# Expert results summed by adding gathers in four chains, two batches at a time, and normalized in pairs

**Profile.** How to read it: one execution, slowest core, us unless ns; L and a number is a source line. 1 busy time by engine, 2 the same in 40 slices (tenths; PEclk the granted TensorE clock), 3 DMA queues, 4 the chain that set the end, 5 groups by cost and what they waited for, 6 DMA issues and landing times. The chain is left out here.

```text
span 939.9 us, 19421 instructions
## 1 busy us (share of the span) xinstructions
PE 794.2 (84%) x5733; PEld 616.9 (66%) x5734; DVE 554.0 (59%) x1870; ACT 423.6 (45%) x1033; POOL 333.5 (35%) x506
## 2 busy tenths in 40 slices
PE   6999999867678898999902769999999999999992
PEld 4788887525567777877401335678788766888882
DVE  3676778694234444445222756788878835555554
ACT  4777777103344454444100313347777854332231
POOL 1121222305545556555477642210100144433430
PEclk9999999879979999999955969999999999999997
DMA  7000000033999999999333200111111023645401
GB/s 258 2 2 2 1 2 24 29 119 114 321 318 331 331 327 338 306 275 276 110 104 90 84 26 8 29 39 36 34 31 37 18 85 67 154 123 116 100 0 46
DMA packets 73034, 110.77 MB, mean 118 GB/s; under 512 B 17328, under 2 KB 45804, under 8 KB 72798
## 3 DMA queue, kind: packets, MB, share of 16 engines
q1 hardware_dynamic: 63482, 90.46, 32.2%
q0 software_dynamic: 9456, 19.15, 7.1%
HBM read 95.51 MB, written 19.57 MB: 122 GB/s over the span
## 5 line engine op out<-in xcount | busy, mean ns | idle before, releaser
L2454 POOL DMA_INDIRECT held<-token_rows,f x127 | 127.1, 1000 | 130.6 <-issue 93.3
L2314 POOL TENSOR_SCALAR newton<-agg 128x1 f32<-128x1 f32 x32 | 7.1, 223 | 288.1 <-DVE agg L1727 288.0
L1661 ACT ACTIVATE held<-ps 128x256 f32<-128x256 f32 x127 | 48.8, 384 | 114.5 <-DMA slot_rows<-held 104.7
L1159 PE MATMUL ps<-shared 128*128 128x512 f32 x408 | 100.4, 395 | 0.0
L1159 PEld LDWEIGHTS ps<-shared 128*128 128x128 f32 x408 | 77.1, 190 | 17.9 <-issue 1.5
L1912 DVE COPY f<-ps 96x128 f32<-96x128 f32 x127 | 36.4, 287 | 69.0 <-PE ps L1221 69.0
L1212 PE MATMUL ps<-wraw,e 128*128 128x192 f32 x256 | 56.5, 345 | 22.6 <-issue 22.2
L2465 POOL DMA_INDIRECT held<-slot_rows,sidx x64 | 62.8, 980 | 34.2 <-issue 18.8
L1904 DVE SCALAR_TENSOR_TENSOR e<-e,held,ps 128x96 f32<-128x96 f32 x127 | 39.4, 310 | 58.4 <-ACT e L1654 57.5
L1647 ACT ACTIVATE e<-ps 128x256 f32<-128x256 f32 x127 | 48.0, 378 | 39.2 <-PE ps L1202 39.1
L1212 PE MATMUL ps<-held,e 128*128 128x192 f32 x252 | 53.6, 335 | 9.4 <-issue 9.3
(11 more groups left out here) (282 smaller groups left out, 2079.7 us busy)
## 6 DMA issues: line engine op xcount, KB each, us to landing
wraw<-in_C_w SPq DMA_DIRECT2D x64, 320.0 KB
held<-in_C_w SPq DMA_DIRECT2D x63, 320.0 KB
slot_rows<-held SPq DMA_DIRECT2D x127, 128.0 KB
kbd<-combine_F SPq DMA_DIRECT2D x15, 512.0 KB
wraw<-in_F_w SPq DMA_DIRECT2D x17, 384.0 KB
kbd<-kbd SPq DMA_DIRECT2D x96, 32.0 KB, 1.9
held<-token_rows,f POOLq DMA_INDIRECT x127
kT<-kbd SPq DMA_DIRECT2D x48, 32.0 KB, 1.9
```

What stands on the lines that cost most here:

```text
L1159: mm = pe.matmul(GU[t][s], w[u][:, (c * 2 + s) * P:(c * 2 + s + 1) * P], xx[:, c, t * HALF:(t + 1) * HALF], start=(i == 0), stop=(i == 5))
L1661: act.activation(yst[i % NY], ps[:, 6 + i % 2, 0:D], ACT.Copy).then_inc(S("S_y"), 1)
L2454: pool.indirect_dma_start(xg[i % NX], None, token_rows, bass.IndirectOffsetOnAxis(tidx[:, i:i + 1], 0), bounds_check=T - 1, oob_is_err=False)\
```

**Timings so far.**

| | us |
|---|---|
| median of 3 runs | 946.84 (943.12 to 949.96) |
| the profiled execution | 941.76, span 939.9 |
| busy TensorE, VectorE, ScalarE, GpSimd | 794.2, 554.0, 423.6, 333.5 |

**Computes.**

```python
def _layernorm(x, axis=-1, eps=1e-05):
    m = jnp.mean(x, axis=axis, keepdims=True)
    v = jnp.var(x, axis=axis, keepdims=True)
    return (x - m) / jnp.sqrt(v + eps)
...
        probs = jax.nn.softmax(logits.astype(jnp.float32), axis=-1)
        routing_weights, selected_experts = lax.top_k(probs, K)
...
        def body(acc, ws):
            wgu, wd, we = ws
            gu = x @ wgu
            gate, up = jnp.split(gu, 2, axis=-1)
            act = jax.nn.silu(gate) * up
            out = act @ wd
            return (acc + we[:, None] * out, None)
...
    x = _layernorm(x + _L0_ffn_ref(x, L0_ffn_gate_weight, L0_ffn_gate_up_weights, L0_ffn_down_weights), axis=-1)
    x = _layernorm(x + _L1_attn_ref(x, L1_attn_Wq, L1_attn_bq, L1_attn_Wk, L1_attn_bk, L1_attn_Wv, L1_attn_bv, L1_attn_Wg, L1_attn_bg, L1_attn_Wo, L1_attn_bo), axis=-1)
```

**Patch.** The two buffers `fin` go. The 8 gathers of a batch form two chains of four: one adds its rows onto `X[:, b]` while the DMA lands, the other writes its first rows into `rest[b]` and adds three more onto them. Two batches are gathered together, so four chains are open at once, and each gather waits for the one before it in its chain. VectorE adds `rest` and `X` with one addition a batch, and computes mean, variance and reciprocal root of two batches by itself, from a bit-shifted seed and three Newton steps. ScalarE normalizes the pair, TensorE transposes each batch within the turn before its projection. The first pair is done ahead of linear attention, the others in turns 1, 3 and 5. The preparation of the bias rows moves from GpSimd, after its last token gather, into VectorE's loop over the tiles, and three DMAs of constants for the next attention move to later turns. GpSimd goes on to linear attention's own roots only when all 64 gathers have landed.

```diff
--- before.py
+++ after.py
@@ -233,7 +235,8 @@
         picked, wcol = hold(2, E0), hold(1, NX)[0]
         top_slot, tile_f, lane_f, tile_x = hold(4, E0)
         endc = hold(1, 1)[0]
-        fin = [held1[:, u * TOP0 * D:(u + 1) * TOP0 * D] for u in range(2)]
+        rest = [held1[:, b * D:(b + 1) * D] for b in range(B)]
+        SUM = {"sums": 1, "stats": 2, "agg": 3, "v": 4, "bits": 5, "seed": 6, "half": 7, "rstd": 16, "shift": 17}
         hot = [held2[:, u * 1024:(u + 1) * 1024].bitcast(F16) for u in range(2)]
         lane_hot = [x[:, 0:1024] for x in hot]
...
             return 0 if k < NW else 16 * len(loads[f"A{k - NW}"])
+
+        def summed(b, what):
+
+            return TABLES + SUM["shift"] * (b // 2) + SUM.get(what, what)
 
...
@@ -786,15 +791,16 @@
                                            tile_position=(0, 64 * r), skip_group_check=True)
                 mm.then_inc(S("D_gmps"), 1)
 
-            def expert_x_T(b0):
-
-                pe.wait_ge(S("xt"), nb("C", b0 + 1))
-                for b in (b0, b0 + 1):
-                    pe.wait_ge(S("xn"), nb("C", b + 1))
-                    for c in range(C):
-                        at_ = (b % 2) * D + c * P
-                        mm = pe.transpose(ps[:, 2, at_:at_ + P], X[:, b, c * P:(c + 1) * P], ident[:, :])
-                    mm.then_inc(S("xtr"), 1)
+            def expert_x_T(b):
+
+                pe.wait_ge(S("S_xn"), b + 1)
+                if b > 0:
+                    pe.wait_ge(S("S_xt"), NT + b)
+                if b > 1:
+                    pe.wait_ge(S("D_qf"), b - 1)
+                for c in range(C):
+                    mm = pe.transpose(ps[:, 2, D + c * P:D + (c + 1) * P], X[:, b, c * P:(c + 1) * P], ident[:, :])
+                mm.then_inc(S("S_xtr"), 1)
 
             def numerators(b):
...
@@ -1031,8 +1037,8 @@
                 mm.then_inc(S("E_otr"), 1)
 
             loaded(pe, "D")
-            pe.wait_ge(S("xt"), nb("C", 5))
-            pe.wait_ge(S("brow"), 2)
+            pe.wait_ge(S("brow"), 3)
+            expert_x_T(0)
             for t in range(B + 1):
                 if at(t - 2) is not None:
                     numerators(t - 2)
@@ -1043,20 +1049,17 @@
                 if t == B - 1:
                     loaded(pe, "E")
                     queries(0)
-                if t == 4:
-                    expert_x_T(4)
                 if at(t) is not None:
-                    if t == 4:
-                        pe.wait_ge(S("xt"), nb("C", 7))
+                    pe.wait_ge(S("S_xt"), NT + t + 1)
                     project(t)
                 else:
                     keys_values(0)
-                if t == 4:
-                    expert_x_T(6)
                 if at(t - 1) is not None:
                     sums(t - 1)
                 if at(t - 3) is not None:
                     linear_project(t - 3)
+                if at(t + 1) is not None:
+                    expert_x_T(t + 1)
             for t in range(B + 1, 2 * B + 2):
                 dn, do, dx = at(t - 2), at(t - 3), LATE.get(t, ())
@@ -1238,15 +1241,7 @@
                     h_T(s - 1)
                 if s >= 2:
                     down(s - 2)
-            for b in range(4):
-                pe_keep_pace(pe, 0, 20)
-            for b in range(4):
-                pe.wait_ge(S("xn"), nb("C", b + 1))
-                if b == 0:
-                    pe.wait_ge(S("S_y"), NT)
-                for c in range(C):
-                    mm = pe.transpose(ps[:, 2 * c, b * P:(b + 1) * P], X[:, b, c * P:(c + 1) * P], ident[:, :])
-                mm.then_inc(S("xtr"), 1)
+            pe_keep_pace(pe, 0, 60)
 
         def pe_moe(pe, L):
@@ -1452,12 +1447,18 @@
                 act.activation(qfT[:, :, :].rearrange("p c q -> p (c q)"), ps[:, 2, 0:D], ACT.Copy)\
                    .then_inc(S("D_qf"), 1)
 
+            def two_normalized(p):
+
+                act.wait_ge(S("S_tables"), summed(2 * p, "shift"))
+                for b in (2 * p, 2 * p + 1):
+                    act.activation(X[:, b, :], rest[b], ACT.Identity, bias=minus_mean[:, b:b + 1],
+                                   scale=rstd8[:, b:b + 1]).then_inc(S("S_xn"), 1)
+
             def expert_x(b):
 
-                act.wait_ge(S("xtr"), nb("C", b + 2))
-                act.activation(XT[:, :, b * P:(b + 2) * P].rearrange("p c (n q) -> p c n q", n=2),
-                               ps[:, 2, :].rearrange("p (n c q) -> p c n q", c=C, n=2), ACT.Copy)\
-                   .then_inc(S("xt"), 2)
+                act.wait_ge(S("S_xtr"), NT + b + 1)
+                act.activation(XT[:, :, tok(b)], ps[:, 2, D:2 * D].rearrange("p (c q) -> p c q", c=C), ACT.Copy)\
+                   .then_inc(S("S_xt"), 1)
 
             def linear_out_T(b):
...
@@ -1557,19 +1559,19 @@
                 if t == B - 1:
                     loaded(act, "E")
                     high_queries(0)
-                if t == 4:
-                    expert_x(4)
+                if at(t) is not None:
+                    expert_x(t)
                 if at(t) is not None:
                     gates(t)
                 else:
                     high_keys(0)
                     values_copy(0)
-                if t == 4:
-                    expert_x(6)
                 if at(t - 1) is not None:
                     features(t - 1)
                 if at(t) is not None:
                     exponentials(t)
+                if t in (1, 3, 5):
+                    two_normalized((t + 1) // 2)
             for t in range(B + 1, 2 * B + 2):
                 do, dx = at(t - 3), LATE.get(t, ())
@@ -1669,9 +1671,7 @@
                     gate(s)
                 if s >= 2:
                     y_copy(s - 2)
-            act.wait_ge(S("xtr"), nb("C", 4))
-            for c in range(C):
-                act.activation(XT[:, c, 0:HALF], ps[:, 2 * c, :], ACT.Copy).then_inc(S("xt"), 2)
+            act.sem_inc(S("xt"), B)
 
         def act_moe(act, L):
@@ -1911,6 +1911,14 @@
                     dve.wait_ge(S("S_down"), i - 1)
                 dve.tensor_copy(hT2[i % 2][0:I0, :], ps[0:I0, 4 + i % 2, 0:P]).then_inc(S("S_ht"), 1)
 
+            def biases():
+
+                loaded(dve, "D")
+                dve.tensor_copy(rows96, braw[:, :]).then_inc(S("brow"), 1)
+                dve.wait_ge(S("brow"), 2)
+                dve.tensor_tensor(brow[32:33, :], braw[32:33, 0:5 * D], brow[32:33, :].bitcast(F32), ALU.subtract)\
+                   .then_inc(S("brow"), 1)
+
             dve.wait_ge(S("S_tables"), TABLE["expert_columns"])
             slot_weights(0)
             for s in range(NT + 1):
@@ -1920,22 +1928,40 @@
                     h_copy(s - 1)
                 if s < NT:
                     hidden(s)
-
-        def expert_sums(dve, b):
-
-            def then(ins, n):
+                if s == 48:
+                    biases()
+
+        def two_expert_sums(dve, p):
+
+            two = slice(2 * p, 2 * p + 2)
+
+            def then(ins, what):
 
                 ins.then_inc(S("S_tables"), 1)
-                dve.wait_ge(S("S_tables"), TABLES + 3 * b + n)
-
-            t = fin[b % 2]
-            dve.wait_ge(S(f"S_x{b % 2}"), GATHERED[b % 2] + 16 * TOP0 * (b // 2 + 1))
-            then(dve.tensor_tensor(t[:, 0:4 * D], t[:, 0:4 * D], t[:, 4 * D:8 * D], ALU.add), 1)
-            then(dve.tensor_tensor(t[:, 0:2 * D], t[:, 0:2 * D], t[:, 2 * D:4 * D], ALU.add), 2)
-            then(dve.tensor_tensor(t[:, 0:D], t[:, 0:D], X[:, b, :], ALU.add), 3)
-            dve.tensor_tensor(zsb[b // 4][:, (b % 4) * D:(b % 4 + 1) * D], t[:, 0:D], t[:, D:2 * D], ALU.add)\
-               .then_inc(S("z"), 1)
-            dve.sem_inc(S("y"), 1)
+                dve.wait_ge(S("S_tables"), summed(2 * p, what))
+
+            for n in range(4):
+                dve.wait_ge(S(f"S_x{n}"), GATHERED[n] + 64 * (p + 1))
+            for b in (2 * p, 2 * p + 1):
+                ins = dve.tensor_tensor(rest[b], rest[b], X[:, b, :], ALU.add)
+            then(ins, "sums")
+            for b in (2 * p, 2 * p + 1):
+                ins = dve.bn_stats(stats8[:, b, :], rest[b])
+            then(ins, "stats")
+            for b in (2 * p, 2 * p + 1):
+                ins = dve.bn_aggr(agg8[:, b, :], stats8[:, b, :])
+            then(ins, "agg")
+            v_, p_, t_, q_, w_ = (newton8[:, n, two] for n in range(5))
+            then(dve.tensor_scalar(v_, agg8[:, two, 1], EPS, None, ALU.add), "v")
+            then(dve.tensor_scalar(t_.bitcast(I32), v_.bitcast(I32), 1, None, ALU.logical_shift_right), "bits")
+            then(dve.tensor_scalar(p_.bitcast(I32), t_.bitcast(I32), -1.0, RSQRT, ALU.mult, ALU.add), "seed")
+            then(dve.tensor_scalar(w_, v_, -0.5, None, ALU.mult), "half")
+            for n, (old, new) in enumerate(((p_, q_), (q_, p_), (p_, rstd8[:, two]))):
+                then(dve.tensor_tensor(t_, old, old, ALU.mult), SUM["half"] + 3 * n + 1)
+                then(dve.tensor_tensor(t_, t_, w_, ALU.mult), SUM["half"] + 3 * n + 2)
```

(74 more changed lines are left out.)

**Estimate beforehand.** The prediction took TensorE's wait for normalized rows, set by GpSimd's gather issues, as the bound. The seventh rotary operation comes 21 us earlier, less 4 us for small losses: 947 - 17 = 930 us, range 918 to 951.

**Effect.** Change in run time: +2.7%.

The kernel after the change takes 970.48 us (967.04 to 973.16, 4 runs) against 946.03 us before (4 runs): 1.0269 of it, 95% interval 1.0236 to 1.0303. It is 24.5 us slower; 930 us was predicted.

A forecast was written before the change was run, and what follows sets the result against it.

The forecast's parts named there:

- That the gap ends when rows come, and GpSimd's issues set that: Before the second layer's attention TensorE waits 40.6 us for normalized rows, set by GpSimd issuing a gather every 1.25 us.
- That gathers in four chains would come every 1.30 us: Expert-row gathers on GpSimd: 1.30 us apart, so a round of four takes 5.2 us and a pair 20.8 us.
- The chains' waits: Each gather waits for the one before it in its chain; a 2.8 us landing fits into the 5.2 us round.
- The sign of a slower end: If an adding gather lands in 8 us, 16 rounds last 128 us, kernel about 970 us; slower by over 1%: 0.16.
- The work behind the gathers on GpSimd: After the last gathers GpSimd clears columns and takes linear attention's first root, about 4.5 us; VectorE waits in order.
- What follows keeps its length: Work after the seventh rotary operation (about 560 us, 21 us earlier) keeps its length, with 4 us taken off separately.
- The biases inside VectorE's loop over the tiles: Later bias preparation inside VectorE's expert loop, one of three small losses put at 4 us together.
- the 4 us that it took off: Allowance of 4 us for a colder TensorE, later bias preparation in VectorE's expert loop, and slower landings.
- From the last pair's rows to the seventh rotary operation: From 541.5 to about 560: GpSimd 4.5 us, VectorE's turn 4.5, pair's sums 6, normalize, transpose and project 3.5.

**Why the prediction was wrong.**

The change was predicted to take 930 us, 17 less than before; it took 970.5 us, 24.5 more. The main cause is the price that an adding gather has on the engine that issues it. An indirect gather of 128 rows x 1 KB that adds holds GpSimd for 1.54 us (median), a plain one for 0.95. There are 56 adding ones in one row of 64. GpSimd issues that row for 113 us; with every gather made plain and nothing else touched it issued it for 81 us, and the kernel took 936.1 us instead of 970.5, 0.991 of the time before. VectorE's first operation on the seventh batch of linear attention (its seventh rotary operation) then came 109.3 us after the first gather instead of 142.2. With the loads of constants moved early in both, making the gathers plain took the kernel from 961.1 to 928.2 us, again 33 us. (These two kernels leave out the additions of six of the eight expert rows and of the token's own row, so they measure the price and are no replacement.)

1. **That the gap ends when rows come, and GpSimd's issues set that: right.** TensorE's 40.6 us of waiting before the change stood for 32 gathers in a row. Asking for two batches moved linear attention's first rotary operation from 517.54 to 502.21 us, though the gathers began 5.5 us later. That is 15 us, where 26 were forecast.

2. **That gathers in four chains would come every 1.30 us: wrong, and this is the step that failed.** The 1.30 us was read from gathers that wait but do not add. The prediction looked for the price of adding in the landing (3.5 to 5 us assumed, 3.95 measured from start to use against 2.85 for a plain one) and checked only that it fits into a round of four gathers, 5.2 us. But the round is set by the issue: 4 x 1.84 = 7.4 us, which no landing time would have shortened. The pairs came every 28.2 us (491.38 to 519.54) instead of every 20.8, and the last was complete near 576.6 us instead of 541.5; counted from the first gather, 116 us instead of 86.

3. **The chains' waits: right that they cost nothing.** The trace shows nine gathers released by a landing, each after 0.3 us of idle, the same as without. That each gather of a chain must wait for the one before is stated by the Trainium skill in "DMA: Bandwidth & Descriptors", Rules for kernel authors: an accumulating DMA reads its destination and writes it later, and nothing protects the bytes in between. No run here left that wait out.

4. **The sign of a slower end: right time, wrong mechanism, and by luck.** The prediction gave 970 us for an adding gather that takes 8 us to land, with the seventh rotary operation near 605; it came at 603.03. Landing took half of 8 us. From the first gather to the last rows it was 116 us by the issue, 15 less than in that case (131), but the gathers began 5.5 us later, and from the last rows to that operation it was 26.4 us instead of 18.5.

5. **The work behind the gathers on GpSimd: foreseen, but sized by the wrong gathers.** VectorE waits in order for linear attention's first root, and GpSimd turns to it only after its last gather. With plain gathers this wait was 6.6 us, with adding ones 16.7. Moving that root ahead of the last gathers gained 10 us (960.3 us), since VectorE then waited 9.9 us for the gathers themselves. About 10 of the 16.7 us follow from the dear issue.

6. **"What follows keeps its length": wrong by 7 to 11 us, a second step that failed.** The three loads of constants had moved behind later roots, as the diff shows, and the prediction did not cost that. The last came at about 630 us, TensorE waited 6.9 us for it, and the stretch from the seventh rotary operation to the end grew from 358.1 to 368.3 us. With the loads put behind the third root, and nothing else changed, it was 357.5 us and the kernel took 961.1 us.

7. **The biases inside VectorE's loop over the tiles: no cost shown.** The prediction had them among the 4 us that it took off. They took 2.4 us once at 321 us (0.88 and 1.48). At 340 us 59 tiles were done against 60 before, and they had been two behind already at 280. The first gather's start moved by 5.5 us over all kernels, and by 4 us between kernels with the same loop, so that difference can't be put down to the change; the biases were not tested alone.

8. **From the last pair's rows to the seventh rotary operation: sized too small.** The prediction had 18.5 us. With plain gathers and early loads it was 25.6 us (541.05 to 566.66). Clearing the columns and the first root took 4.5 us as forecast, but VectorE's own turn took 8.5 us instead of 4.5 (3.0 of them waiting for TensorE), the pair's sums 4.6 instead of 6, and the rest 8.0 instead of 3.5 for normalizing, transposing and projecting.

With the two main missed terms taken out together, plain gathers and loads early, the kernel took 928.2 us against the predicted 930. That it came so near is luck in part. From the first gather to the seventh rotary operation it was 108.0 us, 105 predicted, but the rows came 4 us sooner than in the sum (a gather every 1.25 us, not 1.30) and what followed them took 7 us more, and the first gather started 3.3 us later than before, where 4 us had been taken off for small losses. Correcting only the order of work, with the adding gathers kept, left it at 955.4 us, 1.010 of before. Mending order and loads did not turn the result; taking away the price of adding did.

**What to carry to other kernels.**

Before handing an operation to the DMA, ask what it costs the engine that issues it, not only how long it takes to land; in a row of issues on one engine that price is multiplied by the count, while the landing is paid once. Here adding in the DMA saved VectorE 2.4 us of additions a batch, on an engine that was waiting anyway, for 0.59 us on each of seven gathers, 4.1 us a batch, on the one that was not. And when a move delays an engine, look at everything that stands behind it in its order, constants for the next stage too: here a root and three small loads turned into waits of other engines.

**What the runs showed of the hardware that was not expected.**

- An indirect gather of 128 rows x 1 KB into SBUF holds GpSimd 0.95 us (median) when it writes and 1.54 us when it adds, with the same index list and bytes. The Trainium skill, "DMA: Bandwidth & Descriptors", Anatomy of one DMA, calls the generation of descriptors a small, variable part of a DMA's fixed 2 us; no trace here splits that part out, but the whole instruction holds the issuing engine for 0.95 to 1.54 us, which is not small in a row of 64, and here the measurement decides.
- From start to the waiting engine's first instruction a plain gather took 2.85 us, an adding one 3.95: 1.1 us more, of which the longer instruction can account for 0.59. By the fit in the Trainium skill, "DMA: Bandwidth & Descriptors", Anatomy of one DMA (2.0 us plus bytes at 436 GB/s), 128 KB would be about 2.3 us, an estimate; the plain gather is 0.5 us above it, the adding one 1.6 us.
- With adding gathers the DMA engines were 50% busy at 74 GB/s (467 to 511 us), with the plain ones of before 34% at 98 GB/s, and the queue counted 96 more packets for each. Neither landings nor this load set the pace: the first adding gather, issued after 18.8 us of idle with no other gather open, already held GpSimd for 1.61 us.
